# An attention-and-FFN block on eight cores: prologue re-ordered by engine, value matmuls behind each score chunk, a load ring of eight half tiles, two weights cast by the DMA, one weight loaded later

## The chip, the cores and the metric

The kernel runs on the 8 cores of one Trainium2 chip. Every core runs the same program on its own half of the queries of one of four sequences, with no communication between cores. The metric is the device time of the slowest core in microseconds (us). Engines are named as in the profile: PE (matmuls), DVE (vector), ACT (activations), POOL (GpSimd), and SP, which only issues DMAs.

## What is computed

One transformer layer with adaptive layer norm. `c` gives shifts, scales and gates; attention has no separate value projection in the loop, since its weights are folded beforehand; the two weights of the feed-forward part are rounded to 8 bits with one scale per matrix, so their largest absolute value must be known before any of them can be rounded.

```python
mod = (silu(c) @ wmod).reshape(B, 6, 1, -1)      # sa, ca, ga, sb, cb, gb
h = layernorm(x) * (1 + ca) + sa
k, q, v = h @ Wk.T, h @ Wq.T, h @ Wv.T
alpha = softmax(q @ (k @ Wa.T).T)                # 4096 x 4096 per sequence
x = x + ga * (alpha @ (v @ Wb.T))
h = layernorm(x) * (1 + cb) + sb
# fake_quant(W): scale = max|W| / 127, round(W / scale) * scale
h = gelu(h @ fake_quant(W_fc).T + b_fc + lora)   # 1024 -> 4096
x = x + gb * (h @ fake_quant(W_proj).T + b_proj + lora)
```

## The kernel before

Each core holds 2048 own queries (16 tiles of 128) and all 4096 keys of its sequence. Every engine's instructions are written out in program order by hand (`em`, line 36); an engine runs its list in that order and waits at each instruction for the semaphores given with it. The order in which the Python code emits work is therefore the order of every queue, SP's and POOL's DMA queues included.

Stages, in program order:

- **Fold** (`prologue`, lines 246 to 296). Wa and Wq come through a ring of six 512 KB buffers (`xr`), are cast to bf16 by DVE and ACT, and PE forms Wa'Wq and from it, with Wk, the matrix `M` (q and k folded together). Casts of Wk and the evictions alternate between DVE and ACT.
- **Shift and scale** (lines 298 to 310): 16 tiles of wmod, one DVE step each (`mod_step`, line 207), then two sets of eight narrow fp32 matmuls (`mod_cols`, line 213).
- **Layer norm, transposes, query projection** (lines 312 to 413): 32 tiles of x. Per tile DVE does two `bn_stats`, `bn_aggr`, ACT a square root, DVE a reciprocal and the normalised bf16 tile `xn` (`ln_a`, `ln_b`). Groups of four tiles are transposed by PE (`xt`), own groups are multiplied by `M` (`pj`). The first two score chunks are put behind groups 5 and 6.
- **Attention** (`attention`, line 551): per query tile four chunks of 1024 keys, each two halves of 8 matmuls (`s_half`), a row maximum on DVE, an exponential on ACT (`s_exp`); after the fourth chunk a rescaling (`s_norm`). The probabilities of the tile before are transposed between the halves (`a_tr`), copied from PSUM by ACT to `alT`, and all 64 value matmuls (`pv`, line 507) run in one block after the four chunks. The result is scaled by DVE into `zt`, transposed a tile later (`z_tr`, line 524) and evicted by eight DVE instructions.
- **Background work** (`background`, line 577) rides in the attention: `gap()` is called twice per score chunk and eight times per `pv`, 252 times in all, and emits whatever the table `plan` holds for that number. First 64 loads of 128x1024 fp32 tiles of W_fc and W_proj with a `maximum` each on DVE; at gap 94 `finalize` forms the scales; then 64 tiles are loaded again, rounded by ACT in place (`round_a`), and in two halves a narrow LoRA matmul on PE (`pL`, `lA`, `lB`) and a DVE step give a bf16 row `qo`, which POOL's queue stores to HBM (`round_b`). 16 tiles of Wv and Wb, cast by POOL through the same `qo` (`cast`), and 32 tiles of wmod for the other shifts and gates (`modk`) lie between. All these loads share a ring of three buffers `wr`; load k waits until tile k-3 has been released (lines 586 to 597), and `qo` has two buffers.
- **Output projection** (`outproj`, line 820): Wv Wb' from the stored casts, then 16 tiles of `z` times that, residual, second layer norm. After each tile SP issues the next x load and, through `more()`, one of ten loads of FFN weights: four of `wfc`, then six of `wpj`.
- **FFN** (`ffn`, line 969): four blocks of 512 queries, 32 x 8 and 4 x 64 matmuls each. `wpj` is first needed after 32 x 8 matmuls.

The lines that decide where a background load may start are these:

```python
                if k >= 3 and (k - 3) not in done:      # line 589
                    return
                free = done[k - 3] if k >= 3 else [self.xfree[1 + k]]
                ...
                loaded[k] = self.dma("sync", "wr%d" % (k % 3), ...)
```

## Time and profile before

| | us |
|---|---|
| runs of the kernel before | 1595.02, 1603.75, 1603.59 (median 1603.59) |
| the profiled execution | 1602.44 |
| its span, first to last instruction of the slowest core (core 1) | 1600.9 |
| spans of the other cores | 1579.4 to 1592.2 |
| PE busy in the span | 1277.3 (80%) |
| DVE, ACT, POOL busy | 641.9, 428.7, 119.0 |
| DMA | 211.16 MB, mean 132 GB/s |

PE is the busiest engine, but its busy share is a mean over stages with different limits, so the profile is read stage by stage: how long a stretch lasts, how much of it PE is busy and at which granted clock (1.00 is 2.4 GHz, 0.50 is 1.2 GHz), and what PE waited for. A matmul's printed duration overlaps its neighbour's; the time from one start to the next is what it occupies.

### The profile page before, as it was taken

What the parts mean: (1) busy time and instruction counts of PE and PEld (TensorE: products, weight loads), DVE (VectorE), ACT (ScalarE), POOL (GpSimd) and SP (SyncE); (2) the same over time, 40 slices, a digit from 0 to 9 for tenths busy, and PEclk for the clock granted to TensorE, in tenths of its full rate; (3) what the DMA queues carried; (4) which work ended last, traced back from release to release, by engine and by line L of the source; (5) the groups of instructions that cost most, each with busy time, mean ns of one, the idle gap of its engine ahead of it and who ended that gap; (6) DMA issues with size and microseconds to landing.
All of it is one profiled execution on the core that took longest, in us unless ns stands there. A gap on an engine that the chain in (4) does not pass through costs nothing.

```text
span 1600.9 us, 17268 instructions; the slowest of 8 cores (1579.4 to 1600.9 us)
## 1 busy us (share of the span) xinstructions
PE 1277.3 (80%) x6220; PEld 596.7 (37%) x6220; DVE 641.9 (40%) x1133; ACT 428.7 (27%) x566; POOL 119.0 (7%) x155
## 2 busy tenths in 40 slices
PE   4916743999897666666687768898699999999998
PEld 1413322444443222322343324334344444444443
DVE  2275456767674332545554564246401101001001
ACT  3202223323232232332332333114440140230420
POOL 0000000000001212000000000015300000000000
PEclk9957976999998888989889989999899999999999
DMA  8383223466545656565555544619821101102001
GB/s 274 125 246 108 66 73 92 139 181 185 166 141 159 188 148 181 145 162 156 167 171 167 189 129 162 244 46 303 282 80 38 68 0 53 53 1 79 27 14 66
DMA packets 60948, 211.16 MB, mean 132 GB/s; under 512 B 7328, under 2 KB 7584, under 8 KB 59840
## 3 DMA queue, kind: packets, MB, share of 16 engines
q1 hardware_dynamic: 49424, 170.73, 36.6%
q0 software_dynamic: 11440, 39.33, 6.3%
q8 instruction: 51, 0.84, 0.2%
q14 instruction: 33, 0.27, 0.1%
HBM read 170.71 MB, written 39.32 MB: 131 GB/s over the span
## 4 chain that ended last, share of the span: by engine, by line
PE 59%; DVE 14%; DMA 14%; issue 7%; ACT 4%; SPq 1%; DVEq 0%; POOL 0%; ACTq 0%; POOLq 0%
PE pS L44 31%; PE pO L44 16%; PE pX L44 9%; DMA wfcq_sc<-qo 5%; PE pX L50 3%; DVE qo L76 2%; DVE sm L80 2%; DMA wr<-wpjT_in 2%; DVE pz L67 2%; DMA xr<-wq_in 2%; ACT wr L54 2%; DMA wr<-wfcT_in 2%; DVE lnst L223 1%; DVE lnst L225 1%; DMA xs<-x_in 1%
## 5 line engine op out<-in xcount | busy, mean ns | idle before, releaser
L44 PE MATMUL pO<-xn,alT 128*128 128x512 bf16 x1024 | 252.5, 402 | 0.0
L44 PE MATMUL pS<-pz,wfc 128*128 128x512 bf16 x1024 | 224.2, 381 | 3.6 <-DVE xs L72 2.1
L54 ACT ACTIVATE hid<-pS,bfc,qs 128x512 bf16<-128x512 f32 x128 | 99.2, 777 | 283.1 <-PE pS L44 283.1
L76 DVE SCALAR_TENSOR_TENSOR qo<-wr,pX 128x512 bf16<-128x512 f32 x128 | 87.8, 686 | 172.9 <-ACT wr L54 68.7
L44 PEld LDWEIGHTS pO<-xn,alT 128*128 128x128 bf16 x1024 | 105.1, 103 | 133.9 <-issue 28.5
L44 PE MATMUL pX<-lB,lA 128*128 128x512 bf16 x128 | 53.7, 420 | 124.2 <-DVE qo L76 100.1
L44 PEld LDWEIGHTS pS<-pz,wfc 128*128 128x128 bf16 x1024 | 100.3, 98 | 125.0 <-issue 6.7
L44 PE MATMUL pS<-hoth,pz 128*128 128x512 bf16 x512 | 135.7, 416 | 0.0
L44 PE MATMUL pS<-hown,pz 128*128 128x512 bf16 x512 | 132.5, 409 | 0.3 <-ACT al L54 0.3
L76 DVE SCALAR_TENSOR_TENSOR pO<-pO,qs,gb_bc 128x1024 f32<-128x1024 f32 x8 | 10.3, 1293 | 294.5 <-PE pO L44 294.5
L54 ACT ACTIVATE wr<-wr,kc,qs 128x1024 f32<-128x1024 f32 x64 | 78.8, 1234 | 178.6 <-DMA wr<-wfcT_in 100.8
L80 DVE TENSOR_REDUCE sm<-pS 128x1 f32<-128x512 f32 x128 | 88.0, 687 | 85.0 <-PE pS L44 84.9
L54 ACT ACTIVATE alT<-pX 128x1024 bf16<-128x1024 bf16 x64 | 65.4, 1022 | 182.7 <-PE pX L50 182.6
L44 PE MATMUL pO<-wpj,hid 128*128 128x512 bf16 x512 | 111.8, 379 | 0.0
L44 PE MATMUL pX<-wpj,hid 128*128 128x512 bf16 x512 | 111.8, 379 | 0.0
L54 ACT ACTIVATE al<-pS,sm 128x1024 bf16<-128x1024 f32 x64 | 71.3, 1114 | 135.6 <-DVE sm L72 135.5
L80 DVE TENSOR_REDUCE amx<-wr 128x1 f32<-128x1024 f32 x64 | 76.9, 1215 | 16.7 <-DMA wr<-wpjT_in 9.1
L44 PE MATMUL pS<-hown,M_sb 128*128 128x512 bf16 x256 | 60.7, 402 | 23.9 <-ACT hown L54 15.6
L44 PEld LDWEIGHTS pS<-hoth,pz 128*128 128x128 bf16 x512 | 52.5, 106 | 61.6 <-issue 21.1
L44 PEld LDWEIGHTS pS<-hown,pz 128*128 128x128 bf16 x512 | 52.0, 104 | 59.6 <-issue 13.9
L44 PEld LDWEIGHTS pX<-lB,lA 128*128 128x128 bf16 x128 | 13.2, 103 | 161.8 <-issue 155.4
L44 PEld LDWEIGHTS pX<-wpj,hid 128*128 128x128 bf16 x512 | 50.1, 98 | 60.4
(130 smaller groups left out, 1144.6 us busy)
## 6 DMA issues: line engine op xcount, KB each, us to landing
wr<-wfcT_in SPq DMA_DIRECT2D x64, 512.0 KB, 5.2
wr<-wpjT_in SPq DMA_DIRECT2D x64, 512.0 KB, 4.5
xr<-x_in SPq DMA_DIRECT2D x32, 512.0 KB, 4.4
wr<-wmod_in SPq DMA_DIRECT2D x32, 512.0 KB, 4.7
xr<-wmod_in SPq DMA_DIRECT2D x16, 512.0 KB, 9.4
wfcq_sc<-qo POOLq DMA_DIRECT2D x32, 256.0 KB, 5.8
wpjq_sc<-qo POOLq DMA_DIRECT2D x32, 256.0 KB, 4.7
xs<-x_in SPq DMA_DIRECT2D x16, 512.0 KB, 11.1
```

Of the source, the lines that this page charges most:

```text
L44: return self.em("tensor", lambda e: e.matmul(out=out, lhsT=lhsT, rhs=rhs, start=first, stop=last), waits, "t" if done else None)
L50: return self.em("tensor", lambda e: e.transpose(out=out, in_=in_, identity=idb[:, :]), waits, "t" if done else None)
L54: return self.em("scalar", lambda e: e.activation(out=out, in_=in_, func=func, **kw), waits, "s")
L67: fn = lambda e: e.tensor_scalar(out=out, in0=in0, scalar1=s1, scalar2=s2, op0=op0, op1=op1)
L76: return self.em("vector", lambda e: e.scalar_tensor_tensor(out=out, in0=in0, scalar=sc, in1=in1, op0=op0, op1=op1), waits, "v")
L80: return self.em("vector", lambda e: e.tensor_reduce(out=out, in_=in_, axis=AX.X, op=op, **kw), waits, "v")
L223: v = self.em("vector", lambda e: e.bn_stats(out=st[:, 0:6], in_=src[:, 0:512]), waits, "v")
L225: v = self.em("vector", lambda e: e.bn_stats(out=st[:, 6:12], in_=src[:, 512:1024]), waits, "v")
```

## The change

- **Prologue by engine.** Wk is cast by POOL; the evictions of the second half of the first fold and of `M` go to ACT; the wmod steps stand on DVE right behind the casts of Wa; the normalised tile `xn` is made by POOL; six of eight transposed blocks are evicted by ACT. Layer norm of later tiles is emitted inside `pj`, one tile behind each eighth of a projection, and all score chunks start after the last transposes.
- **Attention.** `pv` is cut into eight parts of 8 matmuls, two behind each score chunk; `alT` has two buffers of a quarter each; the scale of `z` goes to ACT and is written into `pz` in place, its transposes are cut in two halves, one evicted by DVE and one by ACT. `s_norm` is cut into `scale` and `row_sum`, and its small exponential moves ahead of the fourth chunk's.
- **Background.** The ring is one array of eight slots of 512 columns (256 KB); W_fc and W_proj are loaded, reduced and rounded in half tiles (128 + 128), a wmod tile takes two slots. `round_a` is emitted one gap ahead of `round_b`; `qo` has three buffers. `gap()` is called 16 times per query tile, 256 times in all.
- **Wv, Wb.** The 16 loads, POOL casts and stores are replaced by eight DMAs from HBM to HBM on POOL's queue, of 256 rows each, that cast fp32 to bf16 on the way (gaps 20, 36, 52, 68).
- **Output projection, FFN.** The loads of Wv and Wb no longer wait for the stores of the rounded weights; `more()` issues the four `wfc` loads only; the first six `wpj` loads are issued in the FFN after its fourth group of matmuls.

```diff
-        self.alT = at("alT", 4096, BF16, CE + 10240)
-        self.zt = at("zt", 1024, BF16, CE + 18432)
-        self.wr = [at("wr%d" % i, 1024, F32, CE + 20480 + 4096 * i) for i in range(3)]
-        self.qo = [at("qo%d" % i, 1024, BF16, CE + 32768 + 2048 * i) for i in range(2)]
+        self.alT = [at("alT%d" % i, 1024, BF16, CE + 10240 + 2048 * i) for i in range(2)]
+        self.wr = at("wr", 4096, F32, CE + 14336)
+        self.qo = [at("qo%d" % i, 1024, BF16, CE + 30720 + 2048 * i) for i in range(3)]
...
-            xfree[i] = self.cp("scalar" if k % 2 else "vector",
-                               self.wk_b[:, k * 1024:(k + 1) * 1024], b[:], [tk])
+            xfree[i] = self.cp("gpsimd", self.wk_b[:, k * 1024:(k + 1) * 1024], b[:], [tk])
...
+                ev[j] = self.cp("scalar", self.M[:, db * 1024 + eh * 512:
+                                                 db * 1024 + (eh + 1) * 512], bank[j], [t])
...
-        def ln_b(j):
-            i, b, sq = pend[0]
+        pend = []
+
+        def ln_b():
+            j, i, b, sq = pend.pop(0)
             st = self.lnst[:, (j % 4) * 16:(j % 4 + 1) * 16]
             rc = self.em("vector", lambda e: e.reciprocal(out=st[:, 15:16], in_=st[:, 14:15]),
                          [sq], "v")
-            xn_tok[j] = self.ts(self.xn[:, j * 1024:(j + 1) * 1024], b[:], st[:, 12:13],
-                                st[:, 15:16], OP.subtract, OP.mult, [rc, t_fold])
+            out = self.xn[:, j * 1024:(j + 1) * 1024]
+            xn_tok[j] = self.em("gpsimd", lambda e: e.tensor_scalar(
+                out=out, in0=b[:], scalar1=st[:, 12:13], scalar2=st[:, 15:16],
+                op0=OP.subtract, op1=OP.mult), [rc, t_fold], "g")
             xfree[i] = xn_tok[j]
 
-        def ln_a(j):
+        def ln(j):
...
+            if pend:
+                ln_b()
+            pend.append((j, i, b, sq))
...
-                    if ib < 2:
+                    if ib < 3:
...
+                if eb < len(tiles):
+                    ln(tiles[eb])
+                ev[j] = self.cp("scalar", dst[:, :, eb, :],
                                 bank[j].rearrange("p (t c) -> p t c", t=4), [t])
...
+        for j in range(6):
+            ln(j)
+        for j, (acc, prev, dst, plus) in enumerate(cols):
+            ct.append(self.mod_cols(acc, prev, dst, plus, bank[4 + j], ev[4 + j]))
+            ev[4 + j] = ct[-1]
+        xt(0)
+        for j in (6, 7, 8):
+            ln(j)
+        xt(1)
+        pj(0, range(9, 16))
+        xt(2)
+        ln(16)
+        pj(1, range(17, 25))
         xt(3)
-        t_pj = pj(3)
-        self.t_m_free = t_pj
+        xt(4)
+        pj(2, range(25, 32))
+        ln_b()
+        xt(5)
+        xt(6)
+        self.t_m_free = pj(3, ())
+        xt(7)
...
+        if c == 3:
+            mr = self.red(sm[:, 20:21], sm[:, 8:12], OP.min, [mn])
+            self.f_tok = self.act(sm[:, 24:28], sm[:, 8:12], AF.Exp, [mr],
+                                  bias=sm[:, 20:21], scale=-1.0)
...
+    def pv(self, t, c, h):
+
         tk = None
-        for j in range(32):
+        for j in range(4 * h, 4 * h + 4):
+            kb = c * 8 + j
             for vc in range(2):
-                tk = self.mm(self.bank[4 + vc], self.alT[:, j * 128:(j + 1) * 128],
-                             self.xn[:, j * 1024 + vc * 512:j * 1024 + (vc + 1) * 512],
-                             j == 0, j == 31, [self.alT_tok[(t, j // 8)], self.pO_free],
-                             done=(j == 31 and vc == 1))
-            if j % 4 == 3 and j < 31:
-                self.gap()
-        self.alT_free = tk
-        z = self.ts(self.zt[:], self.pO[:], self.small(t)[:, 22:23], None, OP.mult, None,
-                    [tk, self.zt_free, self.linv[t]])
-        self.pO_free = z
-        self.z_tok[t] = z
-        self.gap()
-
-    def z_tr(self, t):
+                tk = self.mm(self.bank[4 + vc], self.alT[c % 2][:, j * 128:(j + 1) * 128],
+                             self.xn[:, kb * 1024 + vc * 512:kb * 1024 + (vc + 1) * 512],
+                             kb == 0, kb == 31, [self.alT_tok[(t, c)], self.pO_free],
+                             done=(j % 4 == 3 and vc == 1))
+        if h == 1:
+            self.alT_free[c % 2] = tk
+        if c == 3 and h == 1:
+            self.pv_tok = tk
+            z = self.act(self.pz[:, t * 1024:(t + 1) * 1024], self.pO[:], AF.Identity,
+                         [tk, self.linv[t]], scale=self.small(t)[:, 22:23])
+            self.pO_free = z
+            self.z_tok[t] = z
...
+        for ic in range(4 * h, 4 * h + 4):
...
+            if h == 0:
+                ev = self.ts(out, src, self.ca1[:, ic:ic + 1], self.sa[:, ic:ic + 1],
+                             OP.mult, OP.add, [tk])
+            else:
+                ev = self.act(out, src, AF.Identity, [tk], bias=self.sa[:, ic:ic + 1],
+                              scale=self.ca1[:, ic:ic + 1])
...
+                self.s_half(t, c, 0)
+                self.gap()
+                if t > 0:
+                    self.a_tr(t - 1, c)
+                tk, mx = self.s_half(t, c, 1)
+                self.s_exp(t, c, mx)
+                self.gap()
+                if c == 3:
+                    self.scale(t, (0, 1, 2))
+                if t > 0:
+                    self.pv(t - 1, c, 0)
+                    self.gap()
+                    if t > 1 and c in (1, 2):
+                        self.z_tr(t - 2, c - 1)
+                if c == 3:
+                    self.scale(t, (3,))
+                    self.row_sum(t)
+                if t > 0:
+                    self.pv(t - 1, c, 1)
+                    self.gap()
...
+            while cur["issue"] < len(jobs):
+                k = cur["issue"]
+                src, rows, n, slot, before = jobs[k]
+                if any(p not in done for p in before):
...
+                free = [tk for p in before for tk in done[p]]
...
+                loaded[k] = self.dma("sync", "wr%d" % slot,
+                                     self.wr[0:rows, slot * 512:(slot + n) * 512], src, free)
...
+                o = state["qo"] % 3
+                v = self.stt(self.qo[o][:, h * 512:(h + 1) * 512], b, MAGIC, self.pL,
+                             OP.subtract, OP.add, [t, s, qo_free[o]])
                 self.pL_free = v
+                release(i, [v])
...
-        def cast(dst):
-            def fn():
-                i, b, tk = take()
-                o = state["qo"] % 2
-                g = self.cp("gpsimd", self.qo[o][:], b[:], [tk, qo_free[o]])
...
+        def recast(k):
+
+            def fn():
+                r0, r1 = k * 256, (k + 1) * 256
+                src, dst = self.wv_in[r0:r1, :], self.wv_hbm[2 * k:2 * k + 2]
+                self.dma("gpsimd", "wvc", dst.rearrange("k p c -> (k p) c"), src)
+                src, dst = self.wbT_in[r0:r1, :], self.wb_hbm[2 * k:2 * k + 2]
+                self.t_wvc = self.dma("gpsimd", "wvc", dst.rearrange("k p c -> (k p) c"), src)
...
+        for k in range(128):
...
-            put(int(k * 1.45), maximum(k), src)
+                r, h = (k - 64) // 2, k % 2
+                src = self.wpjT_in[r * 128:(r + 1) * 128, h * 512:(h + 1) * 512]
+            put(int(k * 0.72), maximum(k), src, n=1)
...
+        for k in range(4):
+            put(20 + 16 * k, recast(k))
...
+                        g = g0 + 3 + int(m * 1.15)
...
+                        put(g - 1, round_a(w), src, n=1)
+                        put(g, round_b(h, blk, dst))
+                        m += 1
+                        while ns < len(side) and ns < m * len(side) / 124:
+                            put(g, side[ns][0], side[ns][1])
+                            ns += 1
...
+        held = [None] * 8
+        for k, o in enumerate(order):
+            n = o[4]
+            if n == 2 and p % 2:
+                p += 1
+            p %= 8
+            before = sorted({held[q] for q in range(p, p + n) if held[q] is not None})
+            for q in range(p, p + n):
+                held[q] = k
+            jobs.append((o[2], o[3], n, p, before))
+            p = (p + n) % 8
...
-                                   [ts_last] + t_q_all))
+                                   [ts_last, self.t_wvc]))
...
-        later = [("f", 0), ("f", 1), ("f", 2), ("f", 3), ("p", 0), ("p", 1), ("p", 2), ("p", 3),
-                 ("p", 4), ("p", 5)]
+        later = [0, 1, 2, 3]
...
+                    if oc == 3:
+                        for i in range(6):
+                            self.wp_load(i)
```

On DVE, where the layer norm begins (`xr_69` to `xr_74` are the six load buffers), before:

```order
L76 SCALAR_TENSOR_TENSOR acc_ca<-xr_72,scol,acc_ca 128x1024
L65 TENSOR_SCALAR sa<-pO 128x8
L65 TENSOR_SCALAR ca_49<-pO 128x8
L223 BN_STATS lnst<-xr_73 128x6
L225 BN_STATS lnst<-xr_73 128x6
L227 BN_AGGR lnst<-lnst 128x2
L223 BN_STATS lnst<-xr_74 128x6
L225 BN_STATS lnst<-xr_74 128x6
L227 BN_AGGR lnst<-lnst 128x2
L318 RECIPROCAL lnst<-lnst 128x1
L67 TENSOR_SCALAR xn<-xr_73,lnst 128x1024
```

and after:

```order
L76 SCALAR_TENSOR_TENSOR acc_ca<-xr_72,scol,acc_ca 128x1024
L222 BN_STATS lnst<-xr_73 128x6
L224 BN_STATS lnst<-xr_73 128x6
L226 BN_AGGR lnst<-lnst 128x2
L222 BN_STATS lnst<-xr_74 128x6
L224 BN_STATS lnst<-xr_74 128x6
L226 BN_AGGR lnst<-lnst 128x2
L309 RECIPROCAL lnst<-lnst 128x1
L222 BN_STATS lnst<-xr_69 128x6
L224 BN_STATS lnst<-xr_69 128x6
L226 BN_AGGR lnst<-lnst 128x2
```

The `xn` instruction has left DVE's list (it stands on POOL), and the statistics now follow the last step of the scale directly: those of six tiles come ahead of the narrow instructions for `sa` and `ca`.

On PE, one query tile in the middle of the attention's first part (`al_75` to `al_79` hold probabilities, `pO` takes the value matmuls, the rows of `zt` and of `idb,pz` are the transposes of a finished tile), before:

```order
L44 MATMUL pS<-hown,pz 128x512 x8
L50 MATMUL pX<-idb,al_79 128x128 x8
L44 MATMUL pS<-hown,pz 128x512 x16
L50 MATMUL pX<-idb,al_75 128x128 x8
L44 MATMUL pS<-hown,pz 128x512 x8
L50 MATMUL pX<-idb,zt 128x128 x8
L44 MATMUL pS<-hoth,pz 128x512 x8
L50 MATMUL pX<-idb,al_76 128x128 x8
L44 MATMUL pS<-hoth,pz 128x512 x16
L50 MATMUL pX<-idb,al_77 128x128 x8
L44 MATMUL pS<-hoth,pz 128x512 x8
L44 MATMUL pO<-xn,alT 128x512 x64
```

and after, from the second chunk on:

```order
L50 MATMUL pX<-idb,pz 128x128 x4
L44 MATMUL pO<-xn,alT_81 128x512 x8
L44 MATMUL pS<-hoth,pz 128x512 x8
L50 MATMUL pX<-idb,al_76 128x128 x8
L44 MATMUL pS<-hoth,pz 128x512 x8
L44 MATMUL pO<-xn,alT_80 128x512 x8
L50 MATMUL pX<-idb,pz 128x128 x4
L44 MATMUL pO<-xn,alT_80 128x512 x8
L44 MATMUL pS<-hoth,pz 128x512 x8
L50 MATMUL pX<-idb,al_77 128x128 x8
L44 MATMUL pS<-hoth,pz 128x512 x8
L44 MATMUL pO<-xn,alT_81 128x512 x16
```

The block of 64 value matmuls is spread as 16 behind each pair of score halves, and the transposes of the finished tile stand between value matmuls, four at a time.

On SP, the loads from the end of the output projection on (`xs` are x tiles, `ou` residual tiles), before:

```order
L84 DMA xs_95<-x_in 128x1024
L84 DMA wpj<-wpjq_sc 128x4x1024
L84 DMA xs_96<-x_in 128x1024
L84 DMA wpj<-wpjq_sc 128x4x1024
L84 DMA xs_97<-x_in 128x1024
L84 DMA wpj<-wpjq_sc 128x4x1024
L84 DMA xs_98<-x_in 128x1024
L84 DMA wpj<-wpjq_sc 128x4x1024
L84 DMA gb_bc<-gb_sc 128x1024
L84 DMA wpj<-wpjq_sc 128x4x1024 x2
L84 DMA ou_113<-x_sc 128x1024
```

and after:

```order
L84 DMA xs_94<-x_in 128x1024
L84 DMA xs_95<-x_in 128x1024
L84 DMA xs_96<-x_in 128x1024
L84 DMA xs_97<-x_in 128x1024
L84 DMA gb_bc<-gb_sc 128x1024
L84 DMA wpj<-wpjq_sc 128x4x1024 x8
L84 DMA ou_112<-x_sc 128x1024
```

The `wpj` loads that alternated with x tiles now stand together behind the last of them and behind `gb_bc`.

## Rows read from the trace of the kernel before

**Rows 1.** Busy time by stretch, all stages and one load burst, core 1:

```profile
core 1: us, PE busy (x) PEld busy (x) DVE busy (x) ACT busy (x) POOL busy (x), PEclk, DMA share, GB/s
0.00:80.00 80.00, 58.50 (x256) 24.91 (x256) 19.58 (x30) 22.36 (x30) 2.11 (x8) 1.00 0.64 200
80.00:285.00 205.00, 98.98 (x577) 58.58 (x578) 119.57 (x229) 49.37 (x90) 0.00 (x0) 0.73 0.39 116
285.00:480.00 195.00, 182.16 (x980) 87.65 (x978) 142.16 (x238) 57.47 (x83) 0.00 (x0) 0.96 0.56 166
480.00:1031.00 551.00, 396.05 (x1851) 178.47 (x1850) 252.14 (x479) 162.63 (x188) 61.85 (x99) 0.89 0.57 168
1031.00:1060.00 29.00, 27.87 (x133) 12.53 (x130) 11.70 (x16) 0.00 (x0) 0.00 (x0) 1.00 0.19 73
1060.00:1145.00 85.00, 67.62 (x352) 32.12 (x352) 48.65 (x96) 29.44 (x39) 40.15 (x27) 0.90 0.80 253
1145.00:1601.00 456.00, 446.14 (x2080) 202.44 (x2080) 48.11 (x50) 107.41 (x139) 14.89 (x21) 0.99 0.14 50
12.00:36.00 24.00, 15.45 (x59) 5.69 (x60) 4.86 (x7) 7.94 (x8) 0.00 (x0) 1.00 0.97 321
```

**Rows 2.** PE in order, 80:285: start, length, instruction, idle before:

```profile
89.59 3.54 PE L44 MATMUL pO<-ones,acc_sa 128*128 128x1 f32 x16 [9.70 <-DVE acc_sa L76]
...
199.53 1.06 PE L50 MATMUL pO<-idb,xn 128*128 128x128 bf16 x16
...
203.35 13.97 PE L44 MATMUL pS<-hown,M_sb 128*128 128x512 bf16 x64 [1.87 <-ACT hown L54]
```

**Rows 3.** Groups by line: busy and mean ns; idle before, with releasers:

```profile
L50 PE MATMUL pO<-idb,xn 128*128 128x128 bf16 x128 | 12.5, 275 | 61.5 <-DVE xn L67 61.5
```

**Rows 4.** DVE in order, one layer norm tile to the next:

```profile
114.82 0.69 DVE L223 BATCH_NORM_STATS2 lnst<-xr 128x6 f32<-128x512 f32 x1
...
116.57 0.81 DVE L67 TENSOR_SCALAR xn<-xr,lnst 128x1024 bf16<-128x1024 f32 x1
117.30 0.68 DVE L223 BATCH_NORM_STATS2 lnst<-xr 128x6 f32<-128x512 f32 x1
```

**Rows 5.** Groups by line, POOL:

```profile
L72 POOL TENSOR_TENSOR xs<-xs,bgb 128x1024 f32<-128x1024 f32 x16 | 37.4, 2339 | 113.7 <-ACT xn L54 113.7
...
L60 POOL CAST qo<-wr 128x1024 bf16<-128x1024 f32 x16 | 16.8, 1048 | 1.4 <-DMA wb_sc<-qo 1.4
```

**Rows 6.** PE in order, one query tile while maxima ride along:

```profile
344.10 13.98 PE L44 MATMUL pO<-xn,alT 128*128 128x512 bf16 x64
357.91 1.89 PE L44 MATMUL pS<-hown,pz 128*128 128x512 bf16 x8
...
370.27 0.61 PE L50 MATMUL pX<-idb,al 128*128 128x128 bf16 x8 [2.22 <-DVE pz L67]
...
376.34 13.98 PE L44 MATMUL pO<-xn,alT 128*128 128x512 bf16 x64
```

**Rows 7.** Groups by line, background work in the attention:

```profile
L76 DVE SCALAR_TENSOR_TENSOR qo<-wr,pX 128x512 bf16<-128x512 f32 x128 | 87.8, 686 | 172.9 <-ACT wr L54 68.7 <-DMA wfcq_sc<-qo 63.9 <-PE pX L44 39.4
L54 ACT ACTIVATE wr<-wr,kc,qs 128x1024 f32<-128x1024 f32 x64 | 78.8, 1234 | 178.6 <-DMA wr<-wfcT_in 100.8 <-DMA wr<-wpjT_in 72.5 <-DVE qs L65 5.3
...
L54 ACT ACTIVATE alT<-pX 128x1024 bf16<-128x1024 bf16 x64 | 65.4, 1022 | 182.7 <-PE pX L50 182.6
...
L44 PE MATMUL pX<-lB,lA 128*128 128x512 bf16 x128 | 53.7, 420 | 124.2 <-DVE qo L76 100.1 <-DVE sm L80 9.3 <-DVE lA L65 8.4
```

**Rows 8.** POOL's DMA queue (packets, MB, share); loads, stores: KB, us to landing:

```profile
q0 software_dynamic: 11440, 39.33, 6.3%
...
wr<-wfcT_in SPq DMA_DIRECT2D x64, 512.0 KB, 5.2
...
wfcq_sc<-qo POOLq DMA_DIRECT2D x32, 256.0 KB, 5.8
```

**Rows 9.** Waits, 1060:1160: us in total, times, longest:

```profile
PE pX L50 <- ACT xn L54: 14.2, 4, 7.2
```

339 lines of the change are left out of this document (124 added, 215 removed).

## The prediction, made before the changed kernel ran

> **What bounds the kernel now.** I read the busy table by stretch first [rows 1]. Its seven stages are the fold (80 us), layer norm to query projection (205), the attention in two parts (195 and 551), Wv Wb' (29), output projection (85) and FFN (456); together 1601. In the FFN PE is busy 446 of 456 at clock 0.99: only fewer matmuls would shorten it. The loss is elsewhere. In 80:285 PE is busy 99 of 205 us at a granted clock of 0.73, and in 480:1031 it is busy 396 of 551 at 0.89. DVE is busy 120 of 205 and 252 of 551, DMA 0.39 and 0.57: no engine is full, so both stretches wait on chains.
>
> In 80:285 the chain is layer norm on DVE. The first transposes of each group were kept from starting for 61.5 us by `xn` from DVE [rows 3]; one tile costs DVE 117.30 - 114.82 = 2.48 us [rows 4], 32 tiles 79 us, and DVE meets PE only at the ends of groups.
>
> In 285:480 only maxima ride along. A query tile there takes 376.34 - 344.10 = 32.2 us, 2.2 of them one wait on the evictions of `z` [rows 6]: PE is nearly full. From 480 on the rounding rides along. The narrow LoRA matmuls found PE idle for 124 us, 100 of them because the DVE step that makes `qo` was late; that step had waited 69 us for ACT's rounding and 64 us for an earlier store of `qo`, and the rounding 173 us for its load [rows 7]. A load lands 5.2 us after issue and a store 5.8 [rows 8]; with three load buffers, one held through two gaps, the next load is issued too late. DMA itself is not full: 168 GB/s here against 321 in a burst with six loads in flight [rows 1].
>
> **The change part by part.** All sums are against the profiled execution: span 1600.9, time 1602.44, so 1.5 us around it; it lies 1.2 under the median of the three runs.
>
> *Fold.* Moving Wk's casts to POOL: eight at the 1.05 us of its cast row [rows 5]; loads of 0.52 MB at 321 GB/s [rows 1] come every 1.6 us, so the last of 24 tiles lands near 12 + 24 x 1.6 = 50 us and is cast by 52; the 128 matmuls that need it are the last of the stretch and start at 80 - 128 x 0.216 = 52. The evictions moved to ACT are 24, each behind a group of 8 matmuls of 1.7 us, on an engine busy 22 of 80: nothing. I take 80 to 81.
>
> *80:285.* PE's own work: two sets of narrow matmuls at 3.54, eight groups of transposes at 2 x 1.06 (a little more at the low clock: 2.3), four projections at 13.8 [rows 2]: 7.1 + 18 + 55 = 80 us. What remains waits: DVE no longer makes `xn`, so a tile costs it 116.57 - 114.82 = 1.75 us [rows 4]. Its order shows three more statistics between the first and the second transposes: 3 x 1.75 and POOL's `xn`, some 7 us with PE idle. Later tiles lie under projections, one per 1.73 us of matmuls, about DVE's 1.75. ACT's eviction of each projection block now stands behind a square root that waits for a load, so a late x tile would hold PE; 32 tiles at 1.6 us are 52 us and start near 75, ahead of need. POOL's `xn` is not in the trace: it reads one fp32 tile and two scalars and writes bf16, bounds 1.05 (its cast) and 2.34 (its two-input add) [rows 5]; it is nearest to the cast. At 2.34 the lockstep inside two projections would add 8 x 0.6 each and the early wait 3: +12. I take 7 + 5 for handoffs: 80 + 12 = 92. Two score chunks (8 us) leave this stretch for the next. The Trainium skill's GPSIMD Engine Reference, section Engine selection, calls one-input operations on GpSimd roughly line-rate and two-input ones about twice as slow as VectorE; the two rows agree with that. By it the sum is this one; by its general advice to keep elementwise work on VectorE it would be the 12 us longer.
>
> *Attention.* PE's floor per query tile is 32.2 - 2.2 = 30.0 [rows 6]; the `z` wait goes, since four transposes and four evictions at a time stand between value matmuls. 15 x 30.0 = 450; the first tile has scores only, 4 x 3.45 = 14; the last value matmuls 13.8 + transposes and waits, 18; 128 LoRA matmuls at 13.81/64 = 0.216, 28; the narrow matmuls for the other shifts and gates and `finalize`, 12. Sum 522. Stalls on top:
> - Maxima, gaps 0 to 91. DVE is busy 142 of 195 us there now [rows 1], 73%; twice as many, half as long maxima in a little less time make it some 80%. Behind a maximum that waits for its load stands the row maximum that the next exponential needs. Loads are 22 half tiles of 0.26 MB per 30 us, 195 GB/s. I take 1 us a tile: 6.
> - Casting DMAs, 8.4 MB read and 4.2 written in four places; bounds 0 (hidden behind the ring) and 4 x 10 (loads held meanwhile, at 321 GB/s). Before them lie eight ready slots; I take 4. They also drop 16 `qo` uses and 16 ring loads from the rounding.
> - `finalize`: 3.
> - Rounding, gaps 96 to 243, 9.2 tiles. A gap takes 0.87 half tiles and 0.27 side jobs, 1.33 slots; eight slots are 6 gaps, at 33 us a tile 12.4 us, less 2.5 from rounding to release: 10 us of lead against a 5.2 us load. A `qo` buffer is reused after two fills of 4.7 us, 9.5 against 5.8. DVE's 252 busy us of the stretch [rows 1] would be 78% of 322; ACT's 163, with the scaling and half the evictions of `z` some 200, 62%. Bounds: 0, and the 173 us of load waits that stand there now [rows 7]. With lead on both I take 2 us a tile: 18.
>
> So 522 + 31 = 553 where 746 stood, and the rest of the 195 and 551 is gone: the late loads, the late stores and the lower clock that goes with PE idle.
>
> *Wv Wb'.* Its loads wait for less and are hidden as before. The last `z` now needs two half transposes in turn: +2, 31.
>
> *Output projection.* PE waited 14.2 us for the normalised tiles in four places, longest 7.2 [rows 9]; `wpj` loads ran beside the x loads at 253 GB/s [rows 1]. With six of ten weight loads gone I take back all but 2.4 at each place, and the late x tiles: 85 to 76.
>
> *FFN.* `wpj`, 8.4 MB, now stands on SP behind `gb_bc`, which waits for the last matmul of the output projection. It is issued a few us into the FFN and needed after 32 x 1.73 = 55 us; at 253 to 321 GB/s it takes 26 to 33, so hidden with 15 us to spare. Without that cover each us late is a us of the end. 456.
>
> Sum: 81 + 92 + 553 + 31 + 76 + 456 = 1289, with 1.5 around it **1290 us**.
>
> **Rivals.**
> 1. *The rounding stays bound by transfers.* It must move 34 MB of weights, 17 of wmod, 17 of stores and 2 more, 69 MB. At 321 GB/s that is 215 us, under the 304 that PE needs; at the stretch's present 168 it is 411, and +89 us over my 322. Against: the present rate is that of a ring with three buffers. For: half tiles mean twice the loads, and eight cores do it at once. Midway, 200 GB/s, 345 us: around 1315; at 168, 1380. I price it at 1350. The Trainium skill speaks for it: DMA: Bandwidth & Descriptors, under Measured, asks for 1 MiB or more per DMA, and the change goes from 512 to 256 KB. By its fit (taken on GpSimd-issued DMAs) of 2.0 us plus bytes over 436 GB/s a lone half tile, an estimate, would take 2.6 us against 3.2; here eight are in flight, not one, and 512 KB loads reach 321 GB/s [rows 1].
> 2. *The value matmuls wait for ACT.* Before, 64 of them followed four copies to `alT`; now each pair of parts follows its own copy of 1.02 us [rows 7] after 1.95 us of PE work (a score half and a LoRA matmul). A half rounding or an exponential in front uses up the slack; 1 us in each of 60 chunks is +60: 1350. Against: ACT is free for 38% of the time by the sum above.
> 3. *The chain, not the ring, holds.* If `qo` steps stay late because each waits for ACT, PE and a store in turn, the 124 us before LoRA matmuls [rows 7] stay, and with my 18 us taken off the time is 1290 + 124 - 18 = 1396.
> 4. *Slower.* The casting DMAs stand in POOL's queue ahead of every `qo` store. If they crawl, the first store waits, `qo` stays taken, DVE stops and PE with it. The first is issued 79 gaps, some 150 us, before the first store; to cost the 312 us that separate my time from the present one, 8.4 MB would need 460 us, below 18 GB/s. The queue's traffic took 6.3% of 16 engines' span for 39 MB, 390 GB/s while it ran [rows 8]. None of it casts.
> 5. *No change:* prologue and attention gain nothing because an unseen wait replaces each. The idle time has two named causes in different stretches; both would have to fail.
>
> **How the numbers follow.** A measurement here tells about 1% from no change. Forecast 0.55; its own range is 1260 (no stall in the attention) to 1330 (POOL at 2.34, 3 us more a tile). Rivals: 0.20, 0.11, 0.08, 0.04, 0.02. Below 1258 no stall at all could be left in the attention: 0.04 of the forecast. Above 1385 lie rivals 3 to 5 and a little of the first, 0.15. So 1258 to 1385 leaves out 0.19. All but rivals 4 and 5 are faster by over 1%: 0.94, within 1% 0.02, slower 0.04.
>
> **What would show it.** The last transposes of the prologue should end near 173 us, with no score chunk before them and PE's clock above 0.9 from 100 on; a tile with maxima should take 30 to 31 us and one with roundings 33 to 35, DMA there near 225 GB/s; waits of ACT's rounding for loads below 20 us in all, of `qo` for stores near none; POOL's `xn` near 1.1 us; no PE wait at the first `wpj` matmul. I am wrong if rounding tiles take over 37 us (then whether ACT waits for loads, or PE for `alT`, tells rivals 1 and 2 apart), if projections run at over 16 us, or if a weight store lands more than 10 us after issue.

## The result, and the profile after

The changed kernel takes 1404.97 us (median; 1403.84 to 1406.28) where the kernel before took 1599.3 in the same rounds: a ratio of 0.879, 95% interval 0.875 to 0.883. So it is faster, but 115 us above the forecast of 1290 and 20 above the upper end of the range. The profiled execution has a span of 1403.9 us on core 5. (In some executions the cores of one die show a lower granted clock and take some per cent longer; the times and ratios here leave these out, and the rows of e11 come from a core of the other die.)

The busy time by stretch, in the columns of [rows 1], with the stretches cut where the same stages begin and end:

```profile
core 5: us, PE busy (x) PEld busy (x) DVE busy (x) ACT busy (x) POOL busy (x), PEclk, DMA share, GB/s
0.00:80.00 80.00, 59.05 (x260) 25.35 (x260) 28.02 (x29) 25.77 (x38) 10.43 (x16) 1.00 0.93 281
80.00:223.00 143.00, 83.93 (x539) 49.95 (x540) 55.93 (x144) 56.55 (x110) 124.52 (x40) 0.80 0.42 116
223.00:440.00 217.00, 179.93 (x987) 87.52 (x985) 135.36 (x282) 70.71 (x107) 0.00 (x0) 0.92 0.73 174
440.00:846.00 406.00, 356.91 (x1878) 167.33 (x1875) 231.42 (x432) 210.54 (x311) 36.64 (x67) 0.97 0.63 188
846.00:877.00 31.00, 29.70 (x132) 13.09 (x132) 9.62 (x9) 1.51 (x4) 0.00 (x0) 0.94 0.43 165
877.00:952.00 75.00, 65.18 (x348) 31.18 (x349) 49.85 (x99) 29.44 (x39) 40.25 (x27) 0.93 0.64 224
952.00:1404.00 452.00, 444.38 (x2088) 202.33 (x2085) 46.59 (x46) 107.29 (x139) 14.91 (x22) 0.99 0.17 61
```

Read it against the sum of the prediction, stretch by stretch (the last column is the run e10, told further down):

| stretch | forecast | changed kernel | e10 |
|---|---|---|---|
| fold | 81 | 79.7 | 79.7 |
| layer norm to first scores | 92 | 143.5 | 96.9 |
| attention | 553 | 623.2 | 557.9 |
| Wv Wb' | 31 | 30.9 | 30.8 |
| output projection | 76 | 74.9 | 75.1 |
| FFN | 456 | 451.6 | 452.3 |
| span | 1289 | 1403.9 | 1292.7 |

Four of six terms hold within 5 us. The miss is 51 us in the second stretch and 70 in the third. In the second, POOL is the one engine that is nearly full, 125 of 143 us. The groups by line, from the page of the changed kernel (busy and mean ns; idle before, releaser):

```profile
L312 POOL TENSOR_SCALAR xn<-xr,lnst 128x1024 bf16<-128x1024 f32 x32 | 120.5, 3782 | 44.4 <-DVE lnst L309 44.4
...
L76 DVE SCALAR_TENSOR_TENSOR qo<-wr,pX 128x512 bf16<-128x512 f32 x128 | 87.8, 686 | 72.2 <-ACT wr L54 33.8
L54 ACT ACTIVATE wr<-wr,kc,qs 128x512 f32<-128x512 f32 x128 | 98.1, 806 | 40.5 <-DMA wr<-wfcT_in 20.9
...
L80 DVE TENSOR_REDUCE amx<-wr 128x1 f32<-128x512 f32 x128 | 81.7, 679 | 34.5 <-DMA wr<-wfcT_in 34.5
...
L44 PE MATMUL pX<-lB,lA 128*128 128x512 bf16 x128 | 49.7, 388 | 33.8 <-DVE lB L60 12.1
```

The first row is the price that the trace of before didn't have: 3.78 us a tile, above both bounds. Three of the others answer to [rows 7]: the `qo` step waits 72 us where it waited 173, ACT's rounding 41 where it waited 179, the LoRA matmuls 34 where they waited 124. These 90 us of PE's time are the larger part of the gain in the attention. The row of `amx`, the maxima, is new: they wait 34.5 us for loads, and the next rows show where.

What PE waited for in 79:223 (us in total, times, longest):

```profile
PE pO L50 <- POOL xn L312: 34.0, 3, 15.3
PE pO L50 <- ACT hown L54: 13.0, 2, 12.7
PE pO L50 <- ACT hoth L54: 6.9, 2, 6.5
```

and in 440:846, where the roundings ride along:

```profile
PE pX L44 <- DVE qo L76: 17.4, 20, 1.8
PE pX L44 <- DVE lB L60: 12.1, 5, 4.1
PE pX L44 <- DVE acc L76: 6.4, 4, 2.0
PE pX L44 <- DVE lA L65: 6.3, 3, 2.3
```

Two events from the order of time (start, length, instruction, idle before; the rows are of POOL, SP's queue and PE): the casting DMAs, the first loads of the ring and the matmuls that wait for the first exponentials; then one refill with the matmuls behind it.

```profile
213.17 0.70 POOL L84 DMA_DIRECT2D wv_sc<-wv_in  x1
...
216.74 0.54 POOL L84 DMA_DIRECT2D wb_sc<-wbT_in  x1
...
221.86 40.24 SPq L84 DMA_DIRECT2D wr<-wfcT_in  x10
...
265.29 3.14 PE L44 MATMUL pS<-hoth,pz 128*128 128x512 bf16 x7 [35.04 <-ACT al L54]
...
541.93 0.38 PE L44 MATMUL pX<-lB,lA 128*128 128x512 bf16 x1 [2.10 <-DVE lB L60]
542.15 3.15 PE L44 MATMUL pO<-xn,alT 128*128 128x512 bf16 x8
```

All eight casting DMAs go out within 4 us, directly behind the last `xn` and ahead of the ring's first load. They hold the maxima's loads: the ring's first eight loads land 32 to 39 us after their issue. A maximum that waits stops DVE; DVE owes the row maximum to the next exponential; and PE stands for 35 us at the third chunk of the first query tile. After that, a tile with maxima takes 29.86 us, and one PE wait of 1.4 us is left in this part. The nine tiles between the small exponentials of tiles 6 and 15 take 40.2 us each:

```profile
461.46 0.30 ACT L54 ACTIVATE sm<-sm 128x4 f32<-128x4 f32 x1 [1.60 <-DVE sm L80]
...
822.97 0.30 ACT L54 ACTIVATE sm<-sm 128x4 f32<-128x4 f32 x1 [2.03 <-DVE sm L80]
```

The two rows of PE at 542 us show what a 2.1 us stall at a refill can drag behind it: eight matmuls in 3.15 us where others take 1.89. In these 5 us the granted clock was 0.66, so PE was at the lower of its two levels, 1.2 GHz, for part of them; it was 1.00 in the 6 us on either side, and 0.97 in the whole stretch:

```profile
541.00:546.00 5.00, 4.07 (x12) 1.57 (x13) 2.76 (x7) 2.20 (x4) 0.00 (x0) 0.66 0.88 263
```

### The profile page after: what moved, and what is told of

Read it like the earlier page. It is cut to its first block, busy times and chain, and to the rows that moved or that the text cites. A ratio compares the mean times of both kernels' runs of the same rounds, so it can differ in the third digit from the quotient of the medians.

```text
span 1403.9 us, 17740 instructions; the slowest of 8 cores (1391.3 to 1403.9 us)
## 1 busy us (share of the span) xinstructions
PE 1219.1 (87%) x6220; PEld 576.8 (41%) x6220; DVE 556.8 (40%) x1037; ACT 501.8 (36%) x746; POOL 226.8 (16%) x171
## 4 chain that ended last, share of the span: by engine, by line
PE 67%; DMA 10%; DVE 9%; issue 6%; ACT 4%; POOL 3%; SPq 0%; DVEq 0%; ACTq 0%; POOLq 0%
PE pS L44 33%; PE pO L44 20%; PE pX L44 10%; DMA wr<-wfcT_in 5%; POOL xn L312 3%; PE pX L50 3%; DMA xr<-wq_in 2%; DMA xr<-wmod_in 2%; DVE sm L80 1%; DVE lnst L222 1%; DVE lnst L224 1%; DVE qo L76 1%; DVE xs L72 1%; DVE acc L76 1%; ACT wr L54 1%
## 5 line engine op out<-in xcount | busy, mean ns | idle before, releaser
L44 PE MATMUL pO<-xn,alT 128*128 128x512 bf16 x1024 | 247.0, 388 | 1.2 <-ACT alT L54 1.2
L44 PE MATMUL pS<-hoth,pz 128*128 128x512 bf16 x512 | 122.9, 385 | 35.0 <-ACT al L54 35.0
L44 PEld LDWEIGHTS pO<-xn,alT 128*128 128x128 bf16 x1024 | 100.3, 99 | 118.3 <-issue 12.6
L312 POOL TENSOR_SCALAR xn<-xr,lnst 128x1024 bf16<-128x1024 f32 x32 | 120.5, 3782 | 44.4 <-DVE lnst L309 44.4
L44 PE MATMUL pS<-hown,pz 128*128 128x512 bf16 x512 | 120.7, 380 | 0.0
L54 ACT ACTIVATE wr<-wr,kc,qs 128x512 f32<-128x512 f32 x128 | 98.1, 806 | 40.5 <-DMA wr<-wfcT_in 20.9
L80 DVE TENSOR_REDUCE amx<-wr 128x1 f32<-128x512 f32 x128 | 81.7, 679 | 34.5 <-DMA wr<-wfcT_in 34.5
L84 POOL DMA_DIRECT2D wfcq_sc<-qo x32 | 17.3, 541 | 389.0 <-DVE qo L76 377.1
L44 PE MATMUL pX<-lB,lA 128*128 128x512 bf16 x128 | 49.7, 388 | 33.8 <-DVE lB L60 12.1
L84 POOL DMA_DIRECT2D out<-ou x16 | 8.5, 532 | 430.6 <-DVE ou L72 430.6
## 6 DMA issues: line engine op xcount, KB each, us to landing
xr<-wmod_in SPq DMA_DIRECT2D x16, 512.0 KB, 10.6
```

What stands on the lines that cost most here:

```text
L44: return self.em("tensor", lambda e: e.matmul(out=out, lhsT=lhsT, rhs=rhs, start=first, stop=last), waits, "t" if done else None)
L54: return self.em("scalar", lambda e: e.activation(out=out, in_=in_, func=func, **kw), waits, "s")
L80: return self.em("vector", lambda e: e.tensor_reduce(out=out, in_=in_, axis=AX.X, op=op, **kw), waits, "v")
L84: return self.em(eng, lambda e: e.dma_start(out=out, in_=in_), waits, "d_" + sem)
L312: xn_tok[j] = self.em("gpsimd", lambda e: e.tensor_scalar(out=out, in0=b[:], scalar1=st[:, 12:13], scalar2=st[:, 15:16], op0=OP.subtract, ...
```

## The experiments

Three causes had to be told apart: POOL's price, the order of the prologue, and the eight DMAs; and in the rounding stretch, whether loads, ACT or something else held PE. All ratios are to the kernel before, taken in the same rounds; the changed kernel has 0.879.

**e4: what POOL asks for.** The form of `xn` goes round by tile number.

```diff
+            if k == 0 or k > 5:  # two operations, scalars from lnst
+            elif k == 1:         # two operations, constants
+            elif k == 2:         # one operation, scalar from lnst
+            elif k == 3:         # one operation, constant
+            elif k == 4:         # tensor_copy
+            else:                # as k == 0, but in place to fp32, then tensor_copy
```

> What one fp32 tile of 128x1024 costs on POOL in other forms, tile by tile in turn: two operations with a scalar per partition each, two operations with constants, one operation with a scalar per partition, one with a constant, a plain cast, and the first form written in place to fp32 with a cast behind it. The values written are not the normalised ones in five of eight tiles. Theory A (each operation of a tensor_scalar is a pass of its own on POOL): one operation takes about half of 3.78, 1.9 us, whatever the scalar is. Rival B (reading a scalar from each partition is what costs): with constants the price falls to about that of the cast, 1.05 us, also with two operations. Rival C (the conversion to bf16 inside an arithmetic operation costs): the form in place on fp32 takes about 1.5 to 2.3 us and the cast behind it 1.05.

The groups by line on POOL, one line for each form:

```profile
L316 POOL TENSOR_SCALAR xn<-xr,lnst 128x1024 bf16<-128x1024 f32 x12 | 45.3, 3780 | 41.7 <-DVE lnst L309 41.7
...
L326 POOL TENSOR_SCALAR xr<-xr,lnst 128x1024 f32<-128x1024 f32 x4 | 15.2, 3790 | 5.8 <-DVE lnst L309 5.8
L318 POOL TENSOR_SCALAR xn<-xr 128x1024 bf16<-128x1024 f32 x4 | 14.5, 3627 | 0.0
L320 POOL TENSOR_SCALAR xn<-xr,lnst 128x1024 bf16<-128x1024 f32 x4 | 11.4, 2845 | 0.0
L322 POOL TENSOR_SCALAR xn<-xr 128x1024 bf16<-128x1024 f32 x4 | 11.1, 2766 | 0.0
...
L324 POOL CAST xn<-xr 128x1024 bf16<-128x1024 f32 x4 | 4.1, 1034 | 0.0
```

A cast takes 1.03 us, one operation with a constant 2.77, a second operation 0.86 more, and a scalar from each partition 0.08 to 0.15 on top. fp32 output costs the same as bf16. So B and C fall, and A holds only in part: the step is from no arithmetic to any (1.7 us), and the second operation costs half of that. The Trainium skill's GPSIMD Engine Reference, section Engine selection, calls one-input work roughly line-rate; the cast bears that out (1.03 us, beside DVE's 0.81 us for the whole `xn` [rows 4]), the one-input `tensor_scalar` doesn't, at 2.77. The measurement decides.

**e1: `xn` back on DVE, in the new order.**

```diff
-            xn_tok[j] = self.em("gpsimd", lambda e: e.tensor_scalar(
-                out=out, in0=b[:], scalar1=st[:, 12:13], scalar2=st[:, 15:16],
-                op0=OP.subtract, op1=OP.mult), [rc, t_fold], "g")
+            xn_tok[j] = self.ts(out, b[:], st[:, 12:13], st[:, 15:16],
+                                OP.subtract, OP.mult, [rc, t_fold])
...
-                self.dma("gpsimd", "wvc", dst.rearrange("k p c -> (k p) c"), src)
+                self.dma("gpsimd", "wvc", dst.rearrange("k p c -> (k p) c"), src,
+                         [self.xn_tok[31]])
```

> xn is written by DVE's tensor_scalar again, in the changed order; the first casting DMA waits for the last xn, so that all eight still go out together after it, as they do in the changed kernel. Theory A (the price of POOL's tensor_scalar holds the layer norm): 32 x 3.78 us leaves POOL, DVE takes 32 x 0.81 us more, and the stretch from the modulation columns to the first scores falls from 143.5 us to 95 to 110; time 1404 - 40 = about 1365. The stall at the first exponentials stays, since the casting DMAs still meet the first ring loads. Rival B (the lockstep of the new order holds it, with transposes, evictions and statistics in turn, whoever writes xn): the stretch stays above 130 us and the time above 1390.

Ratio 0.857 (0.856 to 0.859), 1369 us: 34 us better by the ratio. But the stretch from the columns (79.18) to the first scores (199.02) is still 119.8 us, between the two theories' figures: 24 us went with POOL's price, and 28 above the forecast of 92 stay, whoever writes `xn`. PE waits 36 of these 120 us: 10.6 before the first transposes (for DVE's `ca`, which stands behind the statistics of six tiles), 8.9 before the second, and 16.7 for ACT's evictions. The wait at the first exponentials fell by 12 us, to 22.9: DVE's last `xn` is ready earlier than the projections, so the casting DMAs go out from 177 to 181 us, 17 us ahead of the ring's first load at 197.7, where the changed kernel has 5.

**e2: the casting DMAs paced.**

```diff
-                self.dma("gpsimd", "wvc", dst.rearrange("k p c -> (k p) c"), src)
+                self.dma("gpsimd", "wvc", dst.rearrange("k p c -> (k p) c"), src,
+                         [state["amx"]])
```

> Each pair of casting DMAs waits for the latest maximum at its own gap (20, 36, 52, 68); xn stays on POOL. Theory A (eight of them at once hold the first ring loads for 35 us): the wait of PE for the first exponentials goes, the first tile's last exponential comes about 14 to 18 us after the first scores instead of 53, the tiles with maxima stay near 30 to 32 us, and the time is about 1404 - 33 = 1371. Rival B (their transfer time cannot be hidden anywhere behind the ring): the 35 us come back as four waits of some 8 us in the tiles 2 to 5, and the time stays within 1395 to 1405. Rival C (the stall at the first exponentials is the cold start of the ring, not the casts): the wait of 35 us stays where it is.

Ratio 0.866 (0.863 to 0.869), 1382 us: 21 us better, not 33. The 35 us wait is 1.2 us now, and the ring's first eight loads land after 4 to 8 us, so C falls. From exponential to exponential the tiles with maxima take 36.55, 36.30, 31.63 and 30.51 us where they took 29.86: 16 us came back, where B expected all 35, and 13 of them at the first two pairs. DVE in order of time shows how: a maximum waits for its load behind each pair.

```profile
284.80 0.69 DVE L80 TENSOR_REDUCE amx<-wr 128x1 f32<-128x512 f32 x1 [7.54 <-DMA wr<-wfcT_in]
...
320.90 1.36 DVE L80 TENSOR_REDUCE amx<-wr 128x1 f32<-128x512 f32 x2 [7.10 <-DMA wr<-wfcT_in]
```

**e12: the same bytes without a cast.** The casting DMAs go one by one behind maxima, and eight plain copies stand where they stood.

```diff
+            for src, dst in ((self.wv_in, self.cv_hbm), (self.wbT_in, self.cb_hbm)):
+                self.dma("gpsimd", "pln", dst[r0:r1, :], src[r0:r1, :])
```

> The changed kernel with its casting DMAs issued one by one behind maxima, nine gaps apart (gaps 24 to 87), and, at the place where they had stood together, behind the last xn, eight DMAs that copy the same 8.4 MB from HBM to HBM without a cast, into tensors that nothing reads. They read as much and write twice as much. Theory A (it is the conversion that makes the eight slow): the copies land in under 15 us, PE's wait at the first exponentials falls below 15 us, and the time is 1404 - 35 + 0 to 15 = 1370 to 1385. Theory B (copying 8.4 MB from HBM to HBM at this place is what costs, cast or not): the wait stays at 30 to 40 us, and the time near 1400.

Ratio 0.888 (0.885 to 0.891), 1418 us. The wait at the first exponentials is 45.2 us, so A falls: it isn't the conversion. It is 10 us longer than in the changed kernel, above B's figure too:

```profile
PE pS L44 <- ACT al L54: 45.2, 1, 45.2
```

POOL's queue in 205:280 (packets, MB, share of 16 engines' time), first in the changed kernel, then in this run:

```profile
q0 software_dynamic: 256, 4.19, 51.6%
```

```profile
q0 software_dynamic: 256, 8.39, 66.7%
```

The casting DMAs kept all 16 engines for 0.516 x 75 = 39 us, the plain copies for 50. The 4.19 and 8.39 MB are what was written; 8.4 MB were read each time. Counting both, that is 12.6 MB in 39 us and 16.8 MB in 50: 325 and 336 GB/s, about the 321 of a burst of loads [rows 1], which have HBM on one side only. So in these two runs the bytes on either side count; no third size was run.

**e3: half of `xn` on DVE, and e2's pacing.**

```diff
+            if j % 2:
                 xn_tok[j] = self.em("gpsimd", lambda e: e.tensor_scalar(
...
+            else:
+                xn_tok[j] = self.ts(out, b[:], st[:, 12:13], st[:, 15:16],
```

> Both: even tiles of xn on DVE, odd ones on POOL, and the casting DMAs paced as in the run before. POOL then has 16 x 3.78 = 60 us, DVE 32 x 1.75 + 16 x 0.81 = 69 us, both under PE's 80 us in that stretch. If the two causes are independent, the gains add: the stretch to the first scores falls to 95 to 105 us and the wait at the first exponentials goes; time 1404 - 42 - 33 = about 1329. If the layer norm is held by lockstep and not by an engine's load, the stretch stays above 120 us and the time above 1345.

Ratio 0.846 (0.842 to 0.850), 1348 us. The gains add (34 + 21 = 55 us by e1 and e2, 52 measured), but both fell short of their own expectations, and the stretch is 114.0 us. What PE waited for in it:

```profile
PE pO L50 <- POOL xn L313: 22.8, 2, 11.7
PE pO L50 <- ACT hown L54: 6.3, 2, 5.9
PE pO L50 <- ACT hoth L54: 2.5, 2, 1.8
```

The first row is the first two sets of transposes (11.7 and 11.2 us), the others are sets that follow one another and wait for ACT to empty their banks.

**e6: e3 with another order in the prologue.** The numbers 4 and 6 put the transposes of that group behind the fourth block of a projection.

```diff
-        for j in range(6):
+        for j in range(2):
             ln(j)
...
-        xt(0)
-        for j in (6, 7, 8):
+        for j in range(2, 9):
             ln(j)
+        xt(0)
         xt(1)
...
         xt(3)
-        xt(4)
-        pj(2, range(25, 32))
+        pj(2, range(25, 32), 4)
         ln_b()
         xt(5)
-        xt(6)
-        self.t_m_free = pj(3, ())
+        self.t_m_free = pj(3, (), 6)
         xt(7)
```

> The run with half of xn on DVE and paced casting DMAs (1348 us), with one difference: the columns of the modulation stand behind two tiles of statistics instead of six, tiles 2 to 8 of the layer norm are issued ahead of the first transposes, and the transposes of groups 4 and 6 stand in the middle of a projection, so that no two sets of transposes follow one another late in the stretch. Theory A (what is left over PE's own 80 us there is the lockstep of the order): the waits of 11.7 and 11.2 us before the first and second transposes become about 9 and 3, those on evictions go, the stretch falls from 114 to about 95 us and the time to about 1330. Rival B (the x loads or POOL's 60 us hold it): it stays above 108 us, the time within 1340 to 1355.

The stretch falls from 114.0 to 95.9 us (79.12 to 175.0); the profiled span is 1324.0, the ratio 0.832 (0.826 to 0.839). Stretch and time come out as theory A has them. The waits on evictions went from 11 us to 1, but those for the first tiles of the layer norm are still there: 11.6 us before the first transposes, where about 9 were expected, and 4.9 before the second.

```profile
PE pO L50 <- POOL xn L313: 16.4, 2, 11.6
```

**e5: gaps of their own for refills, rows and columns.** Alone on the changed kernel.

```diff
-                        g = g0 + 3 + int(m * 1.15)
+                        g = max(g0 + 3 + int(m * 1.15), last + 1)
                         if blk == 0 and h == 0:
+                            gmin = max(gmin, g + 1)
...
+                        g = last = max(g, gmin)
...
-                            put(g, side[ns][0], side[ns][1])
+                            alone = side[ns][1] is None
+                            put(g + alone, side[ns][0], side[ns][1])
+                            if alone:
+                                gmin = g + (3 if "row" in side[ns][0].__qualname__ else 2)
```

> The changed kernel with one difference: a refill of lA or lB, a gate row or a column has gaps of its own, in which PE issues no LoRA matmul (one gap after a refill or a column, two after a row). xn on POOL and the casting DMAs are as in the changed kernel. Theory A (PE meets DVE's short chains on pL, lA and lB head on): of PE's 46 us of waits in the stretch with roundings, 34 stand at refills, rows and columns; they fall below 10, and with the lower clock that follows them the time falls to about 1404 - 35 = 1369. Rival B (the roundings lag for want of weights or of DVE and ACT, and the waits only show up at these places): the waits move to the ordinary LoRA matmuls, and the time stays within 1395 to 1410.

Ratio 0.862 (0.856 to 0.868), 1377 us: 27 us better by the ratio, whose interval is wide here. The profiled spans differ by 37 us (1367.2), the attention by 43 (580.5 after 623.2). The LoRA matmuls in 421:805, and the stretch as a whole; then the same stretch of the changed kernel:

```profile
L44 PE MATMUL pX<-lB,lA 128*128 128x512 bf16 x128 | 48.4, 378 | 13.5 <-DVE qo L76 9.8 <-DVE lB L60 1.4 <-DVE lA L65 1.2
```

```profile
421.00:805.00 384.00, 363.01 (x1977) 170.78 (x1976) 242.02 (x465) 216.67 (x321) 36.88 (x67) 1.00 0.66 202
```

```profile
423.00:846.00 423.00, 373.25 (x1969) 175.43 (x1967) 243.15 (x463) 217.50 (x321) 36.64 (x67) 0.97 0.61 184
```

Theory A holds: the waits on refills, rows and columns go from 34 us to under 3, they don't move to the other LoRA matmuls (9.8 us wait for `qo` there, after 8.0), the clock is 1.00, and PE's busy time falls by 10 us for the same matmuls. DVE and ACT do the same work in less time, so neither was the limit, nor were the transfers.

**e7: all together, with early casts.** Three pairs of casting DMAs behind `xn` of tiles 25, 29 and 31.

```diff
+            if j in (25, 29, 31):
+                self.recast((j - 24) // 3)()
```

> All together: half of xn on DVE, the prologue order of the run before, gaps of their own for refills, rows and columns, and three of the four pairs of casting DMAs issued on POOL's queue behind xn of tiles 25, 29 and 31, when the last x loads are out, the fourth behind a maximum. If the parts are independent: 1348 - 19 (order) - 16 (two pairs of casts met the loads of the maxima there) - 35 (own gaps) = about 1280. If the early casts delay the first ring loads, the wait at the first exponentials is back with 10 to 20 us, and the time lies near 1295.

Ratio 0.817 (0.813 to 0.821), 1308 us: a miss by 28, and worse than the second case. The DMA engines were full for 20 us, and the stretch to the first scores took 103.7 us instead of 95.9:

```profile
160.00:180.00 20.00, 13.86 (x77) 6.55 (x76) 4.32 (x10) 12.46 (x21) 6.58 (x6) 0.83 1.01 118
```

The last x tile came late beside the early pairs, and the projection with it, which is the chain that the prediction named for a late x tile (statistics, square root on ACT, eviction behind it). The waits in 145:184:

```profile
DVE lnst L222 <- DMA xr<-x_in: 7.7, 1, 7.7
...
PE pS L44 <- ACT pz L54: 6.1, 1, 6.1
```

The first exponentials then waited 5.1 us, and the fourth pair cost the second tile its 6.5 us as in e2.

**e10: all together, casts one at a time.** As e7, but without the early casts: eight single casting DMAs at gaps 24 to 87, each behind a maximum.

```diff
-        for k in range(4):
-            put(20 + 16 * k, recast(k))
+        for k in range(8):
+            put(24 + 9 * k, recast(k))
```

> Half of xn on DVE, the new prologue order and the gaps of their own, with the casting DMAs one by one: eight places, gaps 24 to 87, nine gaps apart, each behind a maximum. Theory A (a pair of casting DMAs fills all DMA engines for about 10 us, longer than the loads of the maxima can stand; one fills them for 5): the tiles with maxima take 29.9 us throughout, the first exponentials have no wait, and the time is 1324 - 31 (own gaps) - 9 (the two places with pairs) = about 1285. Rival B (the early places cost whatever their size, because the ring has no lead yet after the first tiles): 4 to 10 us remain in the second to fourth tile, and the time is about 1293.

Ratio 0.808 (0.806 to 0.810), 1291 us (1294 in the profiled execution): the fastest version, 113 us below the changed kernel by the ratio. The two stages that had missed, the attention in two parts:

```profile
80.00:173.00 93.00, 74.34 (x502) 43.52 (x503) 65.44 (x156) 53.36 (x106) 61.94 (x16) 0.87 0.55 158
173.00:345.00 172.00, 166.61 (x931) 81.70 (x929) 124.07 (x251) 65.81 (x101) 3.92 (x7) 0.99 0.82 213
345.00:736.00 391.00, 363.38 (x1977) 170.95 (x1976) 242.25 (x463) 217.42 (x325) 37.36 (x68) 1.00 0.68 203
```

The tiles with maxima take 29.86 us with the casts among them: 39 us of all 16 engines' time are hidden when they come in pieces of 5. So A holds for these tiles, and B falls. In time e10 is 6 us above A's sum: the first exponentials still wait 4.0 us, where none was expected, and the own gaps bring 27 us in the tiles with roundings, not 31.

**e8 and e9: the ring.** Six slots in place of eight; then eight slots with full tiles in the roundings.

```diff
-        held = [None] * 8
+        held = [None] * 6
```

> The changed kernel with a ring of six half tiles in place of eight, which is as many bytes as before the change. Theory A (lead is counted in half tiles, and the half tile is what gave it): six slots at 1.33 slots a gap are 4.5 gaps, some 9 us less 2.5 from rounding to release, still more than a load's 4.5 us; the waits of ACT's rounding for loads rise from 39 to 50 to 70 us and the time by 0 to 10 us. Rival B (the two added slots gave the gain): the waits go back towards the 173 us of before and the time rises by 30 us or more.

```diff
-                        put(g - 1, round_a(w), src, n=1)
+                        put(g - 1, round_a(w, h), src if h == 0 else None)
```

> The changed kernel, but the roundings load tiles of 128x1024 (512 KB, two slots) in place of half tiles; a tile is held until its second half is rounded and used. The ring has the same eight slots; maxima keep their half tiles. Theory A (what counts is how many bytes are loaded ahead): a tile's first half is held about one gap longer, which takes half a slot from eight; two slots less cost 20 us in the run before, so the time rises by 0 to 10 us. Rival B (larger transfers run better, as the rule on the size of a DMA has it): landings per byte get shorter, ACT's waits for loads fall below 25 us and the time falls by 5 to 15 us.

Six slots: ratio 0.890 (0.886 to 0.894), about 18 us slower than the changed kernel. Full tiles: 0.887 (0.884 to 0.890), about 13 slower. ACT's waits for loads, e8:

```profile
ACT wr L54 <- DMA wr<-wfcT_in: 47.6, 24, 6.6
ACT wr L54 <- DMA wr<-wpjT_in: 42.0, 17, 7.9
```

They were 20.9 and 17.7 in the changed kernel. e8 lies between its two theories: the two slots are worth 18 us of a gain of 194. In e9 the same two waits are 28.2 and 25.7 us; A's direction holds, a little above its size, and B falls. A full tile of W_fc lands in 5.9 us where the half tiles of e9's own maxima take 3.6:

```profile
wr<-wfcT_in SPq DMA_DIRECT2D x64, 256.0 KB, 3.6
...
wr<-wfcT_in SPq DMA_DIRECT2D x32, 512.0 KB, 5.9
```

The two rows are of different stages; among the roundings of the changed kernel the median of the same half tiles is 5.1 us. By either, a byte travels better in the larger transfer. The Trainium skill's DMA: Bandwidth & Descriptors, under Measured, has bandwidth rise with the size of a DMA; these landings agree. But the first half comes later and its slots are held longer, and by the time it is the smaller transfer that wins here.

**e11: the loads of the second weight back in the output projection.**

```diff
-        later = [0, 1, 2, 3]
+        later = [("f", i) for i in range(4)] + [("p", i) for i in range(6)]
```

> The changed kernel with the first six loads of the second weight put back among the x loads of the output projection, as before the change. By the prediction's step the output projection gives back what it gained: PE's waits for the normalised tiles there go from 2.8 back to about 14 us, the stretch from 75 to 84 us, the time from 1404 to about 1413. Rival: the loads did not cause those waits, and the time stays within 1402 to 1407.

Ratio 0.887 (0.883 to 0.892) from two executions, about 14 us slower. On core 6 the output projection takes 84.4 us (872.29 to 956.67), where it takes 75.0 in the changed kernel (871.76 to 946.75); its waits in 860:960:

```profile
PE pX L50 <- ACT xn L54: 15.2, 3, 8.2
PE pS L44 <- DVE xs L72: 3.1, 3, 2.1
```

9.3 and 0.2 stand there on the same core of the changed kernel. The step was right: "all but 2.4 at each place" is 9.6 us for four places. The other 5 us of the 14 are in the FFN, which takes 456.5 us on this core and 451.6 in the changed kernel; its first matmuls wait 3.6 us for DVE's last steps on the x tiles (`xs`) in e11, and not at all in the changed kernel. So the change gained there too, where the prediction had put nothing.

## Why the prediction was right in direction and wrong in size

The miss of 115 us has four parts: 51 us in the second stretch, from POOL's price and from the lockstep; in the attention 31 from the casting DMAs (a wait of 35 where 4 were allowed) and 39 from the tiles with roundings. The other stretches make up for 7.

- **POOL's price, mis-sized.** The step bounded `xn` on POOL by 1.05 (cast) and 2.34 (two-input add) and took the lower, "nearest to the cast". It takes 3.78. Two-input work was taken for the dear case; e4 shows that on POOL any arithmetic of a `tensor_scalar` costs more, and that the second operation adds to it. With it the 12 us set aside for the upper bound became 24 (e1), 34 of PE's waits standing at `xn`. One sign that the prediction named came as well: the second projection took 19.8 us, over 16, with 4.5 of waits for ACT's evictions in it.
- **The lockstep of the prologue, mis-sized.** "7 + 5 for handoffs": 7 was counted for three statistics between the first and second transposes. With `xn` on DVE (e1) PE waits 36 us in the stretch, at three kinds of place: before the first transposes, before the second, and where transposes or blocks follow one another and wait for ACT. All three were in the order before the run, and only the second was counted. Another order was worth 18 us (e3 to e6): 9 at the evictions and 6 before the second transposes. The wait before the first stayed, 11.7 us and then 11.6: no statistics start before DVE's last wmod step has ended near 80 us, and four tiles are needed. With half of `xn` on DVE and the new order the stretch takes 96 to 97 us, beside 92.
- **The casting DMAs: the step that failed.** "In four places", 4 us. The gap numbers set where POOL's instructions stand in POOL's own order; nothing stood between them, and none waited. The eight went out in 4 us. "Before them lie eight ready slots" was wrong as well: the ring's first load was issued at 221.86, behind them. The upper bound, 4 x 10 us at 321 GB/s, was their true occupancy: 39 us. Paced in pairs they still cost 16 us, singly nothing in the tiles with maxima (e2, e10).
- **The rounding tiles: waits put at nothing.** 33 to 35 us were forecast and 36.2 to 43.6 came. Narrow matmuls and refills were priced as PE work, with none of PE's waits for DVE's short chains on `pL`, `lA` and `lB`: 34 us, and some 10 more at the lower clock behind them (e5). Of the late loads, for which 18 us were set aside, ACT waited 39 us, where the prediction's own sign allowed 20; behind them PE waited 8 us for `qo` at ordinary LoRA matmuls.
- **What held.** Tiles with maxima: 29.86, the PE floor of 30.0. `qo` waits for no store any more. Value matmuls wait 1.2 us for `alT` (3.0 with the transposes that wait for it), so rival 2 falls; rival 1 too, since e5 moves the same bytes at 202 GB/s in less time; and rival 3, since the ring did shorten the chain: 34 us stand before LoRA matmuls, not 124. That its 1396 lies near the 1405 measured is chance. Rival 4's place was right, its mechanism not: the casting DMAs were a cost at the ring's loads, not at the `qo` stores. No PE wait stands at the first `wpj` matmul, and e11 confirms the output projection's 9 us.

That e10 lands at 1291 us, with stretches of 97, 558, 31, 75 and 452 in the profiled execution, says that the sum was that of a kernel with these causes removed: each term was a floor plus the waits that had been thought of. It is not proof of every term: e10's tiles with roundings still take 36.6 us, and its second stretch still has 15.6 us of waits at `xn`. The range failed for the same reason. Its upper end came from rivals that were alternatives to one another, while here several small causes, each with its own place, came together.

## What to carry to other kernels

A planner's numbers order an engine's instructions; they don't space them. Look for what the first one waits for, and if it waits for nothing, assume that all are issued at once. Price an operation on an engine only from a row of the same operation there; where there is none, leave the range open above the dearest row. And wherever an in-order engine meets a short chain on another (a refill, a column, a gate row), either move its next use a gap away or count the round trip as its own time.

## What had not been expected of the hardware

- POOL, 128x1024 fp32: cast 1.03 us, `tensor_scalar` with one operation 2.77 to 2.85, with two 3.63 to 3.79; DVE's whole `xn` takes 0.81 [rows 4]. The output type made no difference.
- DMAs from HBM to HBM occupied the engines for what they read and what they write: 325 GB/s with a cast, 336 without (e12, two runs). The cast shows no cost of its own; by halving what is written it saves 11 us here.
- Eight such DMAs, issued 5 us ahead on POOL's queue, kept the first 256 KB loads of SP's queue from landing for 32 to 39 us; without them ahead these landed after 4 to 8 us (e2).
- A stall of 2 us at one LoRA matmul was followed by eight matmuls in 3.15 us instead of 1.89, at a granted clock of 0.66 in these 5 us; with the stalls gone the granted clock of the stretch went from 0.97 to 1.00 and PE's busy time from 373 to 363 us.
